# Attention output centred and turned back for both head halves at once

## What was changed

`o_n` is laid out chunk first. `attention_part(c)` takes both halves in one 128-column product, behind the normalising of the second half. `back_to_tokens(c)` does the same with 128 rows and stands behind the first expert pair; the addition that makes `x1` stands behind the sixth expert's. `residual_part(0)` moves up behind the 14th head's transposed scores, `residual_part(1)` behind `values(2)`. ScalarE's copy of the second half is made by chunk, and the first transposition waits for the first copy alone.

```diff
--- before.py
+++ after.py
@@ -140,7 +140,7 @@
         first_row = sb("first_row", [P, P])
         o_den = sb("o_den", [P, 2, CC, 4, 2])
         mask_gate = sb("mask_gate", [P, CC])
-        o_n = sb("o_n", [P, 2, CC, 4 * 2 * HD])
+        o_n = sb("o_n", [P, CC, 2, 4 * 2 * HD])
         tanh_x, tanh_f = sb("tanh_x", [P, 2]), sb("tanh_f", [P, 2])
 
 
@@ -538,8 +538,10 @@
                 exponential(n)
                 if n == HEADS_OUT_AFTER:
                     heads_out(0)
-            heads_out(1)
             act.wait_ge(av_done, QUADS)
+            for c in range(CC):
+                cols_ = slice(c * P, (c + 1) * P)
+                a.activation(o_raw[:, 1, cols_], bank[5][:, T:2 * T][:, cols_], ACT.Copy).then_inc(o_read, 1)
             for half in range(2):
                 s = slice(half * NE // 2, (half + 1) * NE // 2)
                 act.dma_start(wo_sb[:, s, :], wo[s].rearrange("e h c -> h e c")).then_inc(wo_in[half], 16)
@@ -708,7 +710,7 @@
                 then(v.reciprocal(o_den[:, half].rearrange("p c j i -> p (c j) i"),
                                   src[:, :, :, 2 * HD:2 * HD + 2].rearrange("p c j i -> p (c j) i")))
                 for c in range(CC):
-                    v.scalar_tensor_tensor(o_n[:, half, c].rearrange("p (j i n) -> p j i n", j=4, i=2),
+                    v.scalar_tensor_tensor(o_n[:, c, half].rearrange("p (j i n) -> p j i n", j=4, i=2),
                                            src[:, c, :, 0:2 * HD].rearrange("p j (i n) -> p j i n", i=2),
                                            mask_gate[:, c:c + 1],
                                            o_den[:, half, c].unsqueeze(3).to_broadcast([P, 4, 2, HD]), ALU.mult,
@@ -765,9 +767,6 @@
             heads_normalised(1)
             eng.wait_ge(xT_mm, 2)
             v.tensor_copy(xT_f[:, 1, :], bank[1][:, 0:P]).then_inc(xTf_dve, 1)
-            eng.wait_ge(back_mm, 2)
-            v.tensor_tensor(x1[:], bank[X1_BANK][:, 0:T], x_sb[:], ALU.add).then_inc(x1_ready, 1)
-
             eng.wait_ge(var_mm, 1)
             d.step(v.tensor_scalar(norms_sq[:, 0:1], bank[7][:, NE:NE + 1], 1.0 / T, EPS, ALU.mult, ALU.add))
             eng.wait_ge(dve, d.n)
@@ -808,6 +807,9 @@
             for e in range(NE):
                 eng.wait_ge(qk_mm, e // 2 + 1)
                 add_expert(e, bank[ring_bank(e // 2)][:, e % 2 * T:(e % 2 + 1) * T], QK_COLS, qk_read)
+                if e == 5:
+                    eng.wait_ge(back_mm, 1)
+                    v.tensor_tensor(x1[:], bank[X1_BANK][:, 0:T], x_sb[:], ALU.add).then_inc(x1_ready, 1)
                 if e == 1:
 
                     then(v.reciprocal(ersum[:], esum[:]))
@@ -1081,7 +1083,7 @@
                 if quad == 0:
                     pe.wait_ge(v_ready, 2 * CC)
                     pe.wait_ge(vpad_ones, 2)
-                    banks[5].take(pe, o_read, 2)
+                    banks[5].take(pe, o_read, 3)
                 if quad == 2:
 
                     pe.wait_ge(o_read, 1)
@@ -1098,6 +1100,8 @@
                 pe.wait_ge(p1_read, NH)
                 ps = banks[4 + 3 * half].take(pe, on_ready, CC * (half + 1))
                 for c in range(CC):
+                    if half == 1 and c == 1:
+                        pe.wait_ge(o_read, 3)
                     last = transpose(ps[:, c * P:(c + 1) * P], o_raw[:, half, c * P:(c + 1) * P], ident)
                 last.then_inc(o_T, 1)
 
@@ -1117,9 +1121,9 @@
                               last_part and k == CC - 1)
                 return last
 
-            def attention_part(half, c):
-                return centred(bank[c][:, half * 64:(half + 1) * 64], c, [o_n[:, half, k, :] for k in range(CC)],
-                               half == 1)
+            def attention_part(c):
+                return centred(bank[c][:, 0:P], c, [o_n[:, k].rearrange("p h n -> p (h n)") for k in range(CC)],
+                               True)
 
             LAG = 8
             VALUES_FROM = 5
@@ -1151,28 +1155,22 @@
                     values(VALUES_AFTER[n])
                 if n == 12:
                     router_norms()
+                if n == 13:
+                    residual_part(0)
             values(2)
+            residual_part(1)
             transpose_heads(0)
             values(3)
-            for c in range(CC):
-                residual_part(c)
             transpose_heads(1)
             ps_x1 = banks[X1_BANK].take(pe, x1_ready, 1)
 
-            def back_to_tokens(half):
-
-                for c in range(CC):
-                    last = mm(ps_x1[64 * half:64 * half + 64, c * P:(c + 1) * P], o_n[:, half, c, :], ident, True, True)
-                last.then_inc(back_mm, 1)
-
-            pe.wait_ge(on_ready, CC)
-            for c in range(CC):
-                attention_part(0, c)
-            back_to_tokens(0)
+            def back_to_tokens(c):
+
+                return mm(ps_x1[:, c * P:(c + 1) * P], o_n[:, c].rearrange("p h n -> p (h n)"), ident, True, True)
+
             pe.wait_ge(on_ready, 2 * CC)
             for c in range(CC):
-                attention_part(1, c).then_inc(xT_mm, 1)
-            back_to_tokens(1)
+                attention_part(c).then_inc(xT_mm, 1)
 
             ps_router = banks[7].take(pe, lg_ready, 1)
             pe.wait_ge(xTf_act, 1)
@@ -1213,6 +1211,10 @@
                     pe.wait_ge(wlo_ready, 2 * k - NF + 2)
                     *_, last = parted_steps(ps, slice(2 * k - NF, 2 * k - NF + 2), QK_COLS)
                 last.then_inc(qk_mm, 1)
+                if k == 0:
+                    for c in range(CC):
+                        last = back_to_tokens(c)
+                    last.then_inc(back_mm, 1)
                 if k == PAIRS - 2:
                     pe.wait_ge(wparts_act, 2)
                     pe.wait_ge(wparts_lo, 1)
```

## The computation

```python
x = x + tanh(g_xattn[0]) * L0_xattn(layernorm(x), ctx, mask, mask, ...)   # 16 heads of 8 channels
x = x + tanh(g_ffn[0])   * L0_ffn(layernorm(x), ...)                      # router and 16 experts for q, k, v
x = x + tanh(g_xattn[1]) * L1_xattn(layernorm(x), ...)                    # scan over the tokens
x = x + tanh(g_ffn[1])   * L1_ffn(layernorm(x), ...)                      # 8 experts, the best one taken

# L0_xattn: heads run over the 128 tokens' axis, positions over the 256 channels
amap = softmax(mask * dot - (1 - mask) * NEG) * mask
out = einsum('bhts,bhds->bhdt', amap, v).reshape(b, HEADS * HEAD_DIM, t)
# L0_ffn starts from layernorm(x): logits, gates, then per expert
q, k, v = mix(q_proj), mix(k_proj), mix(v_proj)      # sum_e w[n, e] * (x[n] @ proj[e])
```

## The kernel as it stood

| quantity | value |
| --- | --- |
| time, median of 3 runs | 97.18 us (96.98 to 98.2) |
| the profiled execution's own time | 98.49 us |
| its span (slowest core, core 2) | 96.7 us; the cores span 93.6 to 96.7 us |
| TensorE busy | 86.2 us, 89% |
| VectorE, ScalarE, GpSimd busy | 63%, 40%, 41% |
| share of TensorE in the chain that ended last | 70% |
| TensorE in that chain, last piece before the expert stage | 16.93 us from 37.42 us |
| that chain's first step off TensorE after 37.42 us | VectorE's `x2`, at 72.49 us |
| granted clock, 33 to 62 us / 62 to 72.5 us | 1.00 / 0.84 |

### One profiled run, no edit

One profiled execution on the slowest core, in us unless ns is written; L12 is line 12 of the kernel. 1 busy time (PEld: TensorE's weight loads), 2 busy tenths in 40 slices (PEclk: granted clock), 3 DMA queues, 4 the chain that ended last, 5 costly groups with the idle time before them and its releaser, 6 DMA issues.

```text
span 96.7 us, 1550 instructions; the slowest of 8 cores (93.6 to 96.7 us)
## 1 busy us (share of the span) xinstructions
PE 86.2 (89%) x518; PEld 70.4 (73%) x518; DVE 60.5 (63%) x174; ACT 38.9 (40%) x93; POOL 39.8 (41%) x42
## 2 busy tenths in 40 slices
PE   5878982999999999999999999999997697899960
PEld 5655871889996648854787788888896696798750
DVE  2489697905998323249967338668007799759670
ACT  6501799752896865604601034518400060041100
POOL 7995070270563860972570000891964301420000
PEclk9999999555999999999999999985999999999997
DMA  2898997698974452999957700000000000000001
GB/s 63 124 277 250 300 273 252 188 184 252 292 223 125 150 144 57 267 314 308 340 208 192 215 27 7 0 0 0 0 0 0 0 0 10 0 0 0 0 0 54
DMA packets 8753, 12.31 MB, mean 127 GB/s; under 512 B 669, under 2 KB 7973, under 8 KB 8746
## 3 DMA queue, kind: packets, MB, share of 16 engines
q1 hardware_dynamic: 6666, 10.12, 38.4%
q10 hardware_dynamic: 2080, 2.10, 6.8%
HBM read 11.82 MB, written 0.13 MB: 124 GB/s over the span
## 4 chain that ended last, share of the span: by engine, by line
PE 70%; DVE 13%; DMA 4%; ACT 3%; issue 3%; POOL 2%; SPq 1%; DVEq 0%; POOLq 0%
PE bank L952 69%; DMA keys_sb<-in_keys_in 4%; DVE xn_masked L673 2%; ACT k_pad L473 2%; DVE hi_k L940 2%; DVE scale_diag L852 1%; ACT w_hi L462 1%; POOL probs L446 1%; POOL probs L450 1%; DVE o_ext L861 1%; DVE p_sum L881 1%; PE bank L1101 1%; DVE mx L687 1%; DVE q_sum L877 1%; POOL rstd L390 1%
## 5 line engine op out<-in xcount | busy, mean ns | idle before, releaser
L408 POOL TENSOR_TENSOR w_lo<-raw_slots,w_hi 128x768 fp32r<-128x768 f32 x10 | 18.3, 1840 | 21.7 <-DVE max_rows L697 9.3
L952 PE MATMUL bank<-ones 128*128 128x256 f32 x81 | 14.1, 325 | 2.2 <-DVE ones L651 1.2
L952 PEld LDWEIGHTS bank<-ones 128*128 128x128 f32 x81 | 12.4, 223 | 3.0 <-DVE ones L651 1.2
L687 DVE TENSOR_REDUCE mx<-bank 128x2 f32<-128x512 f32 x16 | 10.5, 686 | 3.6 <-PE bank L952 3.5
L488 ACT ACTIVATE probs<-bank 128x512 f32<-128x512 f32 x16 | 8.6, 605 | 2.5 <-PE bank L952 2.4
L952 PE MATMUL bank<-k_pad,q_stack 128*128 128x256 f32 x32 | 7.7, 326 | 1.6 <-DVE q_stack L648 1.3
L952 PE MATMUL bank<-w_f,xT_f 128*128 128x512 f32 (+1 forms) x24 | 8.6, 490 | 0.0
L952 PE MATMUL bank<-q_stack_max,k_pad 128*128 128x256 f32 x40 | 7.9, 294 | 0.0
L952 PE MATMUL bank<-w_hi,xT_hi 128*128 128x512 f32 (+1 forms) x24 | 7.7, 383 | 0.0
L806 DVE SCALAR_TENSOR_TENSOR qkv<-bank,w_e,qkv 128x256 f32<-128x256 f32 (+1 forms) x14 | 5.8, 412 | 2.9 <-PE bank L952 2.8
L952 PEld LDWEIGHTS bank<-k_pad,q_stack 128*128 128x128 f32 x32 | 5.6, 215 | 2.2 <-ACT k_pad L473 1.5
(11 more groups left out here) (235 smaller groups left out, 173.5 us busy)
## 6 DMA issues: line engine op xcount, KB each, us to landing
raw_slots<-in_wqkv SPq DMA_DIRECT2D x10, 384.0 KB, 6.0
w_f<-in_wqkv SPq DMA_DIRECT2D x6, 384.0 KB, 8.1
probs<-in_wo ACTq DMA_DIRECT2D x2, 1024.0 KB, 12.8
arena<-in_w SPq DMA_DIRECT2D x1, 1024.0 KB, 11.7
raw_slots<-in_w SPq DMA_DIRECT2D x1, 1024.0 KB, 6.5
const_sb<-in_consts SPq DMA_DIRECT2D x1, 272.0 KB, 6.7
wq_sb<-in_wq_stack SPq DMA_DIRECT2D x1, 256.0 KB, 4.2
k_pad<-hi_k SPq DMA_DIRECT2D x4, 64.0 KB, 2.8
```

What stands on the lines that cost most here:

```text
L408: g.tensor_tensor(w_lo[:, e], w_raw[e % RAW_SLOTS], w_hi[:, e].bitcast(F32), ALU.subtract).then_inc(wlo_ready, 1)
L687: v.tensor_reduce(mx[:, :, n // 4, n % 4], bank[max_bank(n)][:].rearrange("p (c s) -> p c s", c=CC), axis=AX.X, op=ALU.max).then_inc(p1_re ...
L952: return nc.tensor.matmul(out_, lhsT, rhs, start=start, stop=stop)
```

## Measured

Change in run time: +3.7%.

| | before | changed |
| --- | --- | --- |
| time, median of 6 runs | 97.69 us (96.95 to 98.47) | 101.51 us (100.77 to 102.36) |
| ratio | | 1.0367, 95% interval 1.0253 to 1.0481 |
| span of the slowest core, profiled execution | 96.7 us | 99.0 us (core 7) |
| spans of all cores | 93.6 to 96.7 us | 94.8 to 99.0 us |
| cores whose granted clock fell between 37 and 47 us | none of 8 | 4 of 8 (cores 1, 2, 5 and 7) |

The account below looks back on a forecast made before the run. TensorE was taken to bound the kernel: +0.35 - 0.55 + 0.1 - 0.15 = -0.25 us up to the router, then 0.58 us for the turn, net about +0.35 us. Forecast 97.5 us, between 96.8 and 98.4 us.

Parts of the forecast that it names:

- TensorE bounds the stage, and what counts is when it reaches the router's product and what it must do after that.: Whole stage: the chain that ended last runs on TensorE almost without a break from 37.42 us until x2 at 72.49 us.
- The residual's products, moved ahead of the last values product, delay it by 0.47 us.: Before the last values product on TensorE: they cost their full 0.57 us there, so it starts about 0.47 us later.
- the way to a sooner end that was named: At the last values product: unseen TensorE waits for exponentials would hide the residual's parts, ending 0.1 to 0.2 us sooner.
- The router's product comes 0.25 us sooner.: Up to the router's product: transposes +0.35, first turn gone -0.55, centring +0.1, second turn's wait gone -0.15, sum -0.25 us.
- The one turn behind the first pair costs 0.58 us.: Behind the first expert pair: the single turn of o_n stands in full view, 40.38 - 39.80 = 0.58 us.
- Net +0.35 us.: Whole kernel: the sum up to the router, -0.25 us, and the turn's 0.58 us give about +0.35 us.
- A longer pause before the centring could cost clock, 1 to 2 us.: Before the centring: a longer pause could cost granted clock, estimated 1 to 2 us; slower by over 2% had chance 0.07.
- VectorE has room for the addition for `x1`.: On VectorE: the addition for x1 adds 0.4 us where there is slack.
- The rival: Rival B of the experiments: order and work cost the time, the clock fell for another reason; no chance was given.

## Review

### Why the prediction was wrong

The time was forecast at 97.5 us, between 96.8 and 98.4; it was 101.5 us, against 97.7 us before. The main cause: the change takes away the work that TensorE did while it waited for ScalarE and VectorE, so that three idle stretches of 0.40, 0.95 and 0.47 us open within 3.5 us, and behind them the chip grants 1.2 instead of 2.4 GHz to some of the cores. In two profiled executions of the changed kernel that hit 4 and 6 of the 8 cores, each for 1.7 or 3.4 us (10 us at a mean clock of 0.83 or 0.66); the kernel before lost nothing there. With dummy products (products of ones whose result nobody reads) in the stretches and nothing else changed, on one chip, the time went from 102.0 and 102.2 us to 98.6 and 99.4 us (the slowest run with them took 100.3 us, the fastest without 102.0 us), and one core in eight lost the clock instead of six.

- *TensorE bounds the stage, and what counts is when it reaches the router's product and what it must do after that.* TensorE did bound it: the chain that ended last runs on it in both kernels, 70% and 69% of the span. But order and work decide only as long as the granted clock stays the same, and it didn't.
- *The residual's products, moved ahead of the last values product, delay it by 0.47 us.* Right: 0.46 us on a core whose clock was the same in both executions, so the way to a sooner end that was named, hidden waits in front of that product, wasn't there. What this step left out is what they had been good for: they covered the wait for ScalarE's copy, now 0.40 us idle.
- *The router's product comes 0.25 us sooner.* It came at the same moment, 40.22 us in both. The transposes ended 0.40 us later and not 0.35 (37.66 against 37.26 us). The centring began 0.14 us behind VectorE's normalising and the router's product 0.14 us behind VectorE's copy ("issue" in the chain of waits), and the forecast had put both at nothing. The centring cost 0.02 us more than before instead of 0.1. Together 0.05 + 0.14 + 0.14 - 0.08 = 0.25 us.
- *The one turn behind the first pair costs 0.58 us.* It cost 0.44 us at the full clock.
- *Net +0.35 us.* The work alone measured +0.41 us on that core. The sum of order and work was right within 0.06 us, in part by luck: it was 0.25 us too low up to the router's product and 0.14 us too high for the turn.
- *A longer pause before the centring could cost clock, 1 to 2 us.* This is the step that failed: it was named as a side risk without a row behind its price, left out of the sum, seen as one pause where there are three, and priced at about half; all that is slower by over 2% had a chance of 7%. It measured 3.4 us on the cores hit in full, and since the metric is the slowest of eight cores, one such core is enough. The sum closes: a core of the kernel before with 0.76 of the clock at 17 to 24 us and 0.79 at 62 to 70 us spanned 95.1 us; 95.1 + 0.4 + 3.4 = 98.9 us, and the changed kernel's core with the same two figures spanned 99.0 us. In the times it is the same: 101.5 - 97.7 = 3.8 us. The last 0.5 us of the miss is the start, 97.2 us by three runs of the kernel before and 97.7 us by six.
- *VectorE has room for the addition for `x1`.* TensorE's lines in the expert pairs carry no idle time, so this held.

The rival, that order and work cost the time and the clock fell for another reason, falls with two runs. The kernel with the dummy products has the same order and more work and is 3 us faster. And the kernel before, with a stall put on VectorE that left TensorE idle for 4.70 us in one piece, lost the clock on all eight cores; of the 11.9 us by which one of them grew, 5.4 us arose in code that was the same.

Three things stay open. The first is what decides which core is hit. Idle time alone doesn't: the eight cores of the changed kernel's first profile had the same three stretches. The moment goes with it. Over both profiles all nine cores that began the router's product at 37.5 to 39.4 us were hit, and of the seven that began it at 39.8 to 40.4 us one was. All nine early ones had read 0.76 or 1.00 of the clock at 17 to 24 us and the seven late ones 0.55 to 0.62, so a core that lost little clock early came sooner to the stretches and lost it there. The Trainium skill, "TensorE: Matmul & The Clock Gate", section "What's actually happening", says that the chip sets this clock by how busy TensorE has lately been, on a count that runs freely and doesn't start with the kernel; that would make the moment matter, as here, but no run shifted the stretches alone.

The second is whether closing a single stretch is enough. It is suggested: with the middle one filled 0 of 8 cores lost the clock at 37 to 47 us (98.8 us), with the first one 1 of 8 (97.4 to 98.7 us), with the third none (no usable time). Fourteen of these 24 cores began the router's product by 39.1 us, as early as the nine of the changed kernel that were all hit, and all fourteen were spared. But this was on a chip where the changed kernel itself hadn't run.

The third is the 1.4 to 2.2 us by which the kernel with all three filled stays over the kernel before. 0.4 us is the work, and on one core a 1.15 us wait for ScalarE stood ahead of a loss of 1.7 us. There is also a later loss that the kernel before has too, about 1.8 us: the granted clock reads 0.84 at 62 to 73 us on three of its eight cores (0.87 and 0.88 on two more), and 0.84 on six of eight with the dummy products. No run tells whether those made it six.

### What to carry to other kernels

When an instruction that "only fills a wait" is moved, count two things: what it costs where it goes, and the idle stretch that it leaves. On a TensorE-bound stage a bubble of a few tenths of a microsecond needn't be free even when the end of the stage hardly moves: three of them here, 1.8 us together, cost up to 3.4 us in the code behind them, on the slowest of eight cores. Merging two half-size products saves work only if the first one wasn't already running in somebody's shadow; read the brackets of idle time on TensorE's lines, and the clock row by core, before and after.

### What the runs showed of the hardware that was not expected

- No idle stretch of the changed kernel was longer than 0.95 us, and a core without late weights still went to half the clock for 6.8 us (3.4 us lost). With the three stretches filled by dummy products, one core waited 1.15 us in one piece and one 1.80 us, for late copies of ScalarE, and each lost 1.7 us behind it; another waited 0.94 us in one piece and lost nothing.
- In the kernel before with a stall added on VectorE, the stall's additions, each reading one SBUF tile twice, were meant to take 0.33 us and took 0.42 us when nothing disturbed them; the longest took 1.91 us, and five took 5.23 us while GpSimd was making the low parts of the weights:

```profile
36.32 5.23 DVE L706 TENSOR_TENSOR qkv<-x_sb 128x256 f32<-128x256 f32 x5 [1.17 <-PE bank L1108]
...
37.49 3.77 POOL L408 TENSOR_TENSOR w_lo<-raw_slots,w_hi 128x768 fp32r<-128x768 f32 x2 [2.67 <-ACT w_hi L462]
```

The Trainium skill, "SBUF — State Buffer", section "SBUF: two separate sides", says that of a VectorE instruction with two SBUF inputs and a GpSimd instruction that reads SBUF the one that starts first keeps a shared pair of ports for its whole length, and the other waits; the longest addition, 1.91 us beside GpSimd's of about 1.9 us each, agrees. An addition of the same size that stands there in the kernel itself (line 769 of the kernel before) reads one input from PSUM, and took 0.42 us beside the same GpSimd instruction.
